# Two Gelus of a chunk moved behind the Silus of both directions

### What does this kernel compute?

```python
# for each direction d
zxbcdt = x @ in_w.T
xBC = silu(dconv(xBC, conv_w, conv_b))      # 4 taps; gives x (256), B (64), C (64)
y = ssd(dt, A, xh, Bm, Cm) + Dp * xh        # S = S * dA + dt * x B ; y = S C
y = y.reshape(Bsz, L, D_INNER) * silu(z)
y = y * rsqrt(mean(y * y) + EPS) * norm_w
s = y @ out_w.T                             # both directions added

# experts, top 1 of 4
h = gelu(einsum('th,ehi->tei', x, W1) + b1)
y = layer_norm(onehot(argmax(logits)) * h @ Wo + bo + x)
g = silu(y)
x = x + s * g
```

### What does the change do?

In each chunk the Gelus, `gelu(0)` and `gelu(1)`, are issued on ScalarE after the Silus of both directions. Before, each direction's Silus had one Gelu behind them, and after the first one a small Silu of one element (`silu_table`) loaded the Silu table again; that call is gone.

```diff
@@ -1475,9 +1475,8 @@
                             act.activation(xs[:, d, :, :, :], cv[:, d, 0:2, :, :], ACT.Silu)
                             act.activation(BT[:, d, :, :], cv[0:MN, d, 2, :, :], ACT.Silu)
                             act.activation(CT[:, d, :, :], cv[MN:2 * MN, d, 2, :, :], ACT.Silu).then_inc(bc_ready, 1)
-                            gelu(d)
-                            if d == 0:
-                                silu_table()
+                        for j in range(2):
+                            gelu(j)
                         for d in range(2):
                             act.wait_ge(xD_ready, 2 * c + START)
                             for b in range(B):
```

### What does the profiler show before the change?

The page is one execution under the profiler, slowest core; times in us unless marked ns, Lnnn a source line. Parts: engine busy times, 40 slices in busy tenths (PEclk is TensorE's granted clock), DMA queues, the critical chain, the costliest instruction groups (busy, mean ns, idle before and its releaser), DMA issues. The chain is left out here.

```text
span 799.3 us, 16127 instructions
## 1 busy us (share of the span) xinstructions
PE 702.7 (88%) x5831; PEld 568.4 (71%) x5831; DVE 479.1 (60%) x1264; ACT 350.7 (44%) x797; POOL 266.9 (33%) x358
## 2 busy tenths in 40 slices
PE   5996799998878999678799967847999999999997
PEld 2556797667777748678674767746787787787777
DVE  5376551563322075223307866449999999999993
ACT  3543236544322564223346211116475466457452
POOL 3000167401100001001106255123646745845843
PEclk9899899999986999879999977667999999999999
DMA  8200201105443202435401010013000000000001
GB/s 280 63 2 1 91 31 48 56 5 176 152 141 103 76 2 84 142 104 175 148 5 46 11 28 27 2 37 88 1 0 0 0 0 0 0 0 0 0 1 53
DMA packets 31552, 43.53 MB, mean 54 GB/s; under 512 B 4477, under 2 KB 24061, under 8 KB 31369
## 3 DMA queue, kind: packets, MB, share of 16 engines
q1 hardware_dynamic: 29448, 38.57, 15.3%
q0 software_dynamic: 2048, 4.20, 1.7%
HBM read 34.50 MB, written 8.26 MB: 53 GB/s over the span
## 5 line engine op out<-in xcount | busy, mean ns | idle before, releaser
L862 POOL TENSOR_TENSOR og_g<-o_g,gate 128x512 f32<-128x512 f32 x32 | 40.7, 1272 | 337.8 <-DVE o_g L1020 308.9
L1035 DVE TENSOR_TENSOR obuf<-bank,we 128x128 f32<-128x128 f32 x39 | 11.3, 291 | 106.0 <-PE bank L625 106.0
L616 PE MATMUL bank<-xTr_all,we 128*128 128x128 f32 x312 | 45.8, 293 | 25.5 <-DMA we<-in_we 25.5
L699 ACT ACTIVATE qT<-bank 128x512 f32<-128x512 f32 x32 | 19.1, 598 | 110.0 <-PE bank L582 110.0
L727 ACT ACTIVATE hT<-bank,we 128x128 f32<-128x128 f32 x156 | 44.4, 370 | 49.0 <-PE bank L616 49.0
L524 PE MATMUL bank<-xT,wqkv 128*128 128x512 f32 x128 | 62.9, 615 | 0.0
L1273 PE MATMUL bank<-xm,e1w 128*128 128x256 f32 x256 | 60.3, 381 | 2.2 <-issue 1.1
L616 PEld LDWEIGHTS bank<-xTr_all,we 128*128 128x128 f32 x312 | 40.9, 205 | 27.6 <-DMA we<-in_we 27.6
L1113 DVE TENSOR_SCALAR ebuf<-ebuf 128x512 f32<-128x512 f32 x64 | 27.9, 435 | 53.2 <-ACT ebuf L781 53.2
L989 DVE TENSOR_TENSOR sm<-bank,causal 128x512 f32<-128x512 f32 x64 | 41.1, 683 | 29.8 <-PE bank L542 29.8
L1727 DVE SCALAR_TENSOR_TENSOR cv<-bank,convw,cv 128x256 f32<-128x256 f32 x144 | 57.7, 472 | 0.0
(11 more groups left out here) (270 smaller groups left out, 1682.0 us busy)
## 6 DMA issues: line engine op xcount, KB each, us to landing
we<-in_we SPq DMA_DIRECT2D x39, 578.0 KB, 3.9
xs_sorted<-zero_t SPq DMA_DIRECT2D x1, 2496.0 KB, 13.3
eo_sorted<-obuf SPq DMA_DIRECT2D x39, 64.0 KB, 1.5
xTr_all<-xs_sorted SPq DMA_DIRECT2D x9, 256.0 KB, 4.3
wqkv<-in_w_qkv SPq DMA_DIRECT2D x2, 768.0 KB, 8.5
x_all<-in_x SPq DMA_DIRECT2D x4, 256.0 KB, 3.5
e1w<-in_e1w SPq DMA_DIRECT2D x1, 1024.0 KB, 5.9
out_x<-Mm SPq DMA_DIRECT2D x4, 192.0 KB, 2.0
```

What stands on the lines that cost most here:

```text
L616: m = pe.matmul(o[:, i * P:(i + 1) * P], w[:, i * P:(i + 1) * P], x, start=True, stop=True)
L862: pool.tensor_tensor(og_g[:, :, :], o_g[:, :, :], gate[:, :, p * P:(p + 1) * P], ALU.mult).then_inc(og_ready, 1)
```

### How fast was the old version?

| | |
|---|---|
| time, median of 3 runs | 799.15 us (792.01 to 799.56) |
| the profiled execution's own time | 800.86 us |
| its span in the profile | 799.3 us |
| mean granted TensorE clock | 0.927 of full speed |
| PE (TensorE matmul) busy | 702.7 us (88%) |
| DVE (VectorE) busy | 479.1 us (60%) |
| ACT (ScalarE) busy | 350.7 us (44%) |
| POOL (GpSimd) busy | 266.9 us (33%) |
| ScalarE table loads in the second layer's loop | 32 of 1.28 us |

### What did the forecast say?

The prediction took TensorE to bound the second layer's loop, busy 28.84 of 29.00 us a chunk. It summed 799 + 22 (wait for the first Gelu) + 9 (TensorE's clock) = 830 us, range 818 to 845.

### What happened to the run time?

| | before | after |
|---|---|---|
| time, median | 799.36 us (4 runs, 792.01 to 801.63) | 849.95 us (4 runs, 848.89 to 850.38) |
| the profiled execution's own time | 800.86 us | 848.89 us |
| its span | 799.3 us | 847.3 us |
| start of a chunk to start of the next, from the second chunk on | 29.04 us | 34.95 to 36.53 us |
| ScalarE busy in the span | 350.7 us | 331.5 us |

The account below looks back on a forecast made before the run.

Parts of the forecast that it names:

- The direction: Whole kernel: slower by over 1% with chance 0.94, within 1% 0.04, faster by over 1% 0.02.
- the mechanism: Second layer's loop: the later first Gelu frees its PSUM bank late, so TensorE stands 2.75 us in each of 8 chunks.
- the term for TensorE's clock: Second layer's loop: half or more chunks fall for 3 to 7 us, losing half; some 9 us, range 0 to 25.
- TensorE bounds the loop, and what ScalarE saves is worth nothing.: Second layer's loop: TensorE busy 28.84 of 29.00 us a chunk; ScalarE's saved 1.28 + 1.28 + 0.20 us lies off the critical path.
- The first Gelu moves behind the second direction's Silus: Second layer's chunks: Gelu ends at 651.15, not 646.18; TensorE's fourth decay transposes wait from about 648.4, 22 us in all.
- TensorE can't win it back: Second layer's loop: TensorE's program order is fixed and has no slack to recover the 2.75 us a chunk.
- the later xtok copies: Second layer's chunks: they start about a microsecond later, but less late than TensorE, so they add nothing.
- The strongest way out: Second layer: earlier conv sums avoid the bank wait, each chunk starts 1 us earlier, about 791 us; faster 0.02, within 1% 0.04.

### Why was the prediction wrong?

The prediction was 830 us, 818 to 845; 849.95 us was measured. The direction and the mechanism held; the term for TensorE's clock was sized wrong.

- **TensorE bounds the loop, and what ScalarE saves is worth nothing.** Right. With the new order of the Gelus, but with the group of transposes that waits for the first Gelu moved to another PSUM bank, so that it no longer waited, ScalarE was busy 14.17 us instead of 17.15 in 29 us, and the kernel took 797.37 us, 1.001 times the one before. With the same banks and the old order a chunk took the same 28.89 us. The Trainium skill, "ScalarE: Activation LUTs", section "Rules for kernel authors", says to group functions by table set and do all of one set before switching; the change does just that. The two loads of 1.28 us a chunk are indeed gone, but they lay beside the critical path.
- **The first Gelu moves behind the second direction's Silus, and the fourth group of decay transposes (L 1,1), which uses its bank, waits for it: 2.75 us in each of 8 chunks, 22 us.** Right. The gap in the changed kernel is 2.7 us in every chunk. With the gap filled by spare matmuls, so that only the late start was left, a chunk took 31.97 us against 29.04, 2.93 more, which makes 23 us.
- **TensorE can't win it back, and the later xtok copies (ScalarE's copies of the transposed x behind the Gelus) add nothing.** Right. With the gap filled, L 1,1 started 2.88 us later in its chunk than in the kernel before, and the chunk grew by 2.93 us.
- **The clock: behind the gap half or more of the chunks fall to the low clock for 3 to 7 us and lose half of that, some 9 us in all, 25 at most.** This step failed, by its size. The granted clock fell to 0.50 in all 8 chunks, for 6.8 us in four and 10.2 us in four. A fall of 6.8 us costs 3.04 us (35.01 us for a chunk against 31.97), one of 10.2 us about 4.5 us (36.49 to 36.53 against 31.97). Four of each make 30.3 us, more than three times the 9. The difference of whole kernels says 28 us: 849.95 with the idle gap, 821.69 with the same wait filled. The bound didn't follow from the step's own conditions either: 8 chunks at 7 us, half of it lost, are 28 us and not 25, and 4 chunks at 3 us are 6, so that 9 us lies near the low end. The prediction had weighed two gaps in the first layer of the kernel before, one of 2.48 us that was followed by 0.50 for 3 us and one of 2.88 us that wasn't. But other falls of that trace lasted 6.8 and 10.2 us (from 465.7 to 472.5 us, and from 475.9 to 486.2 us), and the 9 us goes by the shortest kind.
- **The strongest way out, that VectorE's conv sums, and with them the Gelu, come earlier.** It didn't happen. The Silus of the second direction, which wait for these sums, start 13.7 us after the start of their chunk both before (676.91, chunk from 663.21) and after (663.09, chunk from 649.38). VectorE's work for the sums starts behind a wait for TensorE of up to 1.2 us, and ScalarE idled 3.60 us until they were done.

The main cause, outright: L 1,1 on TensorE waits for a Gelu that now runs 5 us later in the chunk. The wait itself is 23 us; the fall of TensorE's clock behind the idle gap is the other 28 us by whole kernels, 30 by the chunks. The chunks are the closer measure: in the profiled executions the second layer, from its loop to the end, took 53.7 us more, and 23.4 + 30.3 comes to that. That one wait, put back alone into the kernel that had the new order and the other bank and was as fast as the one before, gave 849.97 us.

Here a wait of 2.7 us that recurs in each chunk made the clock fall in each chunk: 8 falls for 8 gaps. The Trainium skill describes such a pattern in "TensorE: Matmul & The Clock Gate", section "HAM oscillation — how this bites in real kernels", for a wait on a DMA that lets every tile start at the low clock. The trace agrees that the falls recur, for a wait on ScalarE; with the gap cut to 1.42 us they came in 2 chunks of 8.

### What carries over to other kernels?

Before moving an operation that drains a PSUM bank, look up which job fills that bank next and when TensorE gets there; that job, and not the reader of the result, is the deadline. Price an idle gap that a TensorE-bound loop gets in every round at more than its length: here 2.7 us of it cost 5.9 to 7.5 us a chunk (34.95 to 36.53 us against 29.04). Where the late operation can't be moved back, giving the two jobs different banks cost nothing here and took the whole loss away (849.95 to 797.37 us).

### What did the runs show of the hardware?

- The clock fell although TensorE was busy 92% of each chunk (32.12 of 35 us). It fell 0.2 to 2 us after a gap of 2.7 us had ended, in 8 of 8 cases; behind gaps of 1.42 us in 2 of 8, some 2.2 us after their ends. In the chunks of the loops with the gap filled or L 1,1 in another bank it never fell; there only the first chunk has a gap over 0.2 us, of 0.7 to 1.1 us.
- The fall came when TensorE was busy again, and it stayed down for 6.8 or 10.2 us though TensorE had no idle time in them.
- Useless matmuls in the gap made the kernel faster: 849.95 us with TensorE idle, 821.69 us with 2.6 us of spare work a chunk, and still 836.76 us with 5.2 us of it.
- At the low clock the duration of one matmul tells too little of the loss, as the durations overlap. A 128x128 matmul of L1354 has 421 ns at 0.50 against 275 ns at 1.00, 1.5 times as much; but 16 of them took 3.62 us against 1.95, which is a start every 213 ns against every 112 ns, 1.9 times. Over the mix of matmuls in a fall of 6.8 us the cost was 3.04 us, a bit under the half of it.
